# A graph layer on one core: a ring of tiles sorted by quarter, the last two tiles in two lots each, and two normalisations on ScalarE

## What was changed

The ring's dimensions change from (place, quarter part, column) to (part, place, column). The places of a wrapped pair then lie at a constant step, and one matmul takes both tiles in every pair; where the pair wraps, the second tile's columns come first in PSUM. The place of x at the start moves to the last part of places 3 and 4. Tile 63 comes in lots of (1024, 1024) columns instead of (512, 512, 512, 256, 256). Tiles 60 and 61 are normalised by ScalarE, with a shift that GpSimd computes, instead of by VectorE, and the moments of tile 62 are taken after the last turn.

```diff
-    LOTS = {TILES - 2: (1024, 1024), TILES - 1: (512, 512, 512, 256, 256)}
+    LOTS = {TILES - 2: (1024, 1024), TILES - 1: (1024, 1024)}
...
-        ring = sb("ring", [P, RING, SPT, QUAD])
+        ring = sb("ring", [P, SPT, RING, QUAD])
...
-        x_sb = ring[:, RING - 1, :, :].rearrange("p s w -> p (s w)")[:, 0:XP * F].rearrange("p (m k) -> p m k", k=F)
+        x_sb = ring[:, SPT - 1, RING - 2:RING, :].rearrange("p i w -> p (i w)")[:, 0:XP * F].rearrange("p (m k) -> p m k", k=F)
...
         def lots(n):
-            place = ring[:, n % RING, :, :].rearrange("p s w -> p (s w)")
             at = 0
             for k, width in enumerate(LOTS[n]):
-                yield k, at, width, place[:, at * SPT:(at + width) * SPT].rearrange("p (s w) -> p s w", s=SPT)
+                yield k, at, width, ring[:, :, n % RING, at:at + width]
                 at += width
...
+            def tile_apply(t):                       # ScalarE, tiles 60 and 61
+                act.wait_ge(late_shift_ready, t + 1)
+                nc.scalar.activation(late_normed[:, t, :], late_ps[t][:, 0:F], ACT.Identity,
+                                     bias=late_shift[:, t:t + 1], scale=late_rstd[:, t:t + 1]
+                                     ).then_inc(late_applied, 1)
...
             def multiply_pair(i, chunk):
                 e = chunk % 2
-                first, second = 2 * i % RING, (2 * i + 1) % RING
-                at = slice(chunk * SQ, (chunk + 1) * SQ)
-                start, stop = chunk < 2, chunk >= CHUNKS - 2
-                if second > first:
-                    rows = ring[:, first:second + 1, :, at].rearrange("p i s w -> p (i s) w")
-                    return nc.tensor.matmul(acc[i % 2][e * F:(e + 1) * F, 0:2 * P], h[:, chunk, :], rows,
-                                            start=start, stop=stop)
-                nc.tensor.matmul(acc[i % 2][e * F:(e + 1) * F, 0:P], h[:, chunk, :], ring[:, first, :, at],
-                                 start=start, stop=stop)
-                return nc.tensor.matmul(spill[e * F:(e + 1) * F, 0:P], h[:, chunk, :], ring[:, second, :, at],
-                                        start=start, stop=stop)
+                low, high = sorted((2 * i % RING, (2 * i + 1) % RING))
+                rows = ring[:, :, low:high + 1:high - low, chunk * SQ:(chunk + 1) * SQ].rearrange("p s i w -> p i s w")
+                return nc.tensor.matmul(acc[i % 2][e * F:(e + 1) * F, 0:2 * P], h[:, chunk, :], rows,
+                                        start=(chunk < 2), stop=(chunk >= CHUNKS - 2))
...
                     elif (n, k) == (END, 1):         # VectorE, after each lot
                         row_shift(LAST - 1)
-                        tile_apply(0)
                     elif (n, k) == (END + 1, 0):
                         tile_moments(1)
-                    elif (n, k) == (END + 1, 1):
-                        tile_apply(1)
-                    elif (n, k) == (END + 1, 3):
-                        tile_moments(2)
+            tile_moments(2)
             tile_rstd(2)
             tile_apply(2)
...
-                elif n == RING - 1:                  # GpSimd, before a tile's loads
+                elif n == RING - 2:
                     pool.wait_ge(x_transposed, GROUPS)
...
+                pool.tensor_tensor(late_scaled[:, t:t + 1], late_moments[:, t, 0:1], late_rstd[:, t:t + 1],
+                                   ALU.mult).then_inc(late_scaled_ready, 1)
+                pool.wait_ge(late_scaled_ready, t + 1)
+                pool.tensor_tensor(late_shift[:, t:t + 1], late_scaled[:, t:t + 1], minus_one[:, t:t + 1],
+                                   ALU.mult).then_inc(late_shift_ready, 1)
```

More of the change, by code:

```diff
@@ L49, in gnn_residual_layernorm @@
     MAGIC = 0x5F3759DF - (1 << 31)
-    assert XP == 2 * SQ and CHUNKS == XP and SPT * QUAD >= XP * F
+    assert XP == 2 * SQ and CHUNKS == XP and 2 * QUAD >= XP * F
     assert all(sum(widths) == QUAD for widths in LOTS.values())
@@ L92, in gnn_residual_layernorm @@
         late_rstd = sb("late_rstd", [P, TPB])
+        late_scaled = sb("late_scaled", [P, POOLED])
+        late_shift = sb("late_shift", [P, POOLED])
+        minus_one = sb("minus_one", [P, POOLED])
         acc = [pb(f"acc{i}", [P, ROWS]) for i in range(2)]
@@ L97, in gnn_residual_layernorm @@
         h_ps = [pb(f"h_ps{g}", [P, GROUP * 2 * F]) for g in range(2)]
-        spill = h_ps[0]
         late_ps = [h_ps[0], h_ps[1], pb("late_ps0", [P, F]), pb("late_ps1", [P, F])]
@@ L129, in gnn_residual_layernorm @@
         late_rstd_ready = sem("late_rstd_ready")
+        late_scaled_ready = sem("late_scaled_ready")
+        late_shift_ready = sem("late_shift_ready")
+        late_applied = sem("late_applied")
         root_ready = sem("root_ready")
@@ L152, in gnn_residual_layernorm, with wraps @@
                 lot_turns[n, k] = max(lot_turns.values(), default=0) + SPT * width // TURN
-        def spills(i):
+        def wraps(i):
             return 2 * i % RING == RING - 1
@@ L170, in _ @@
             for t in range(TPB):
-                sp.wait_ge(late_normed_ready, t + 1)
+                if t < POOLED:
+                    sp.wait_ge(late_applied, t + 1)
+                else:
+                    sp.wait_ge(late_normed_ready, t - POOLED + 1)
                 sp.dma_start(out_tile[t], late_normed[:, t, :]).then_inc(last_stored, 16)
@@ L208, in _ @@
                     act.wait_ge(rows_ready, b - 1)
-                if spills(i):
-                    for half, bank in enumerate((acc[i % 2], spill)):
-                        nc.scalar.activation(sum_t[:, b % 2, (t + half) * P:(t + half + 1) * P], bank[:, 0:P],
+                if wraps(i):
+                    for half in range(2):
+                        nc.scalar.activation(sum_t[:, b % 2, (t + half) * P:(t + half + 1) * P],
+                                             acc[i % 2][:, (1 - half) * P:(2 - half) * P],
                                              ACT.Identity, bias=bias_col[:, 0:1]).then_inc(sum_left, 1)
@@ L227, in _ @@
                 elif t == 1 and b == LAST:
+                    tile_apply(0)
                     normalise(LAST - 1)
+                elif t == 2 and b == LAST:
+                    tile_apply(1)
         @block.tensor
@@ L307, in _ @@
                     if chunk == 1:
[L308 to L312, removed]
+                        for half in range(2):
+                            add_x(2 * i + half, acc[i % 2], (1 - half if wraps(i) else half) * P)
                     elif chunk == CHUNKS // 4 and t == 0 and b > 0:
@@ L322, in _ @@
                     for chunk in range(CHUNKS):
-                        last = multiply(n, chunk, ring[:, n % RING, :, chunk * SQ:(chunk + 1) * SQ])
+                        last = multiply(n, chunk, ring[:, :, n % RING, chunk * SQ:(chunk + 1) * SQ])
                         if chunk == 1:
@@ L395, in tile_apply @@
             def tile_apply(t):
[L396 to L399, removed]
+                dve.wait_ge(root_ready, (t - POOLED + 1) * (STEPS * 2 + 2))
                 nc.vector.tensor_scalar(late_normed[:, t, :], late_ps[t][:, 0:F], late_moments[:, t, 0:1],
@@ L409, in _ @@
                     dve.wait_ge(part_landed[n % RING][s], (n // RING + 1) * 16)
-                    turn(ring[:, n % RING, s, :].rearrange("p (c r) -> p c r", r=SQ)).then_inc(part_turned, 1)
+                    turn(ring[:, s, n % RING, :].rearrange("p (c r) -> p c r", r=SQ)).then_inc(part_turned, 1)
                 if b < BLOCKS - 2:
@@ L458, in load_part @@
                 pool.indirect_dma_start(
-                    ring[:, n % RING, s, :], None, adj_quarters,
+                    ring[:, s, n % RING, :], None, adj_quarters,
                     bass.IndirectOffsetOnAxis(ap=quarter[:, j:j + 1], axis=0),
@@ L470, in _ @@
             pool.memset(eps[:, :], EPS).then_inc(consts_zeroed, 1)
+            pool.memset(minus_one[:, :], -1.0).then_inc(rest_zeroed, 1)
             pool.wait_ge(consts_zeroed, 4)
@@ L498, in _ @@
                     pool.wait_ge(consts_ready, 1)
-                    pool.wait_ge(rest_zeroed, 2)
+                    pool.wait_ge(rest_zeroed, 3)
                     lot = 0
@@ L532, in _ @@
                                    ALU.pow).then_inc(late_rstd_ready, 1)
+                pool.wait_ge(late_rstd_ready, t + 1)
+                pool.tensor_tensor(late_scaled[:, t:t + 1], late_moments[:, t, 0:1], late_rstd[:, t:t + 1],
[3 more added lines that the diff above has]
+                                   ALU.mult).then_inc(late_shift_ready, 1)
 _INS = ['x', 'adj', 'L0_gnn_W', 'L0_gnn_b']
```

## The program it belongs to

```python
N, F = 8192, 64                     # x: (8192, 64), adj: (8192, 8192), all float32
h = x @ W
out = x + adj @ h + b
mean = out.mean(-1); var = out.var(-1)
return (out - mean) / sqrt(var + 1e-5)
```

## The kernel as it stood

| | |
|---|---|
| median of three runs | 670.89 us |
| the profiled execution, its own time | 670.71 us |
| its span in the trace | 668.9 us |
| TensorE (PE) busy | 547.1 us (82%), granted clock 0.923 on the mean |
| VectorE (DVE) busy | 607.5 us (91%) |
| ScalarE (ACT), GpSimd (POOL) busy | 47.2 us, 288.2 us |
| queue of the indirect DMAs | 268.45 MB, 96.7% of the 16 DMA engines' span |

### Profiler output for the unedited kernel

How to read it: one execution, slowest core, us unless ns; L and a number is a source line. 1 busy time by engine, 2 the same in 40 slices (tenths; PEclk the granted TensorE clock), 3 DMA queues, 4 the chain that set the end, 5 groups by cost and what they waited for, 6 DMA issues and landing times.

```text
span 668.9 us, 13015 instructions
## 1 busy us (share of the span) xinstructions
PE 547.1 (82%) x5952; PEld 438.6 (66%) x5952; DVE 607.5 (91%) x431; ACT 47.2 (7%) x143; POOL 288.2 (43%) x355
## 2 busy tenths in 40 slices
PE   4698896978969699686987958789695996998896
PEld 4665774655856467674665746566584674798896
DVE  3899999989999999899999989999998989989997
ACT  3400000000000000010010000000010000001010
POOL 7704445153452524544154451434525145357750
PEclk9987897998979989898997979989799897999898
DMA  9999999999999999999999999999999999999992
GB/s 357 421 422 422 421 418 420 421 421 420 420 421 421 421 420 421 421 419 422 421 416 423 420 420 421 419 422 416 421 412 424 420 411 422 411 422 420 416 395 72
DMA packets 41382, 273.50 MB, mean 409 GB/s; under 512 B 5488, under 2 KB 7408, under 8 KB 9456
## 3 DMA queue, kind: packets, MB, share of 16 engines
q0 software_dynamic: 38208, 268.45, 96.7%
q1 hardware_dynamic: 2880, 4.20, 1.8%
q10 hardware_dynamic: 240, 0.03, 0.0%
HBM read 270.57 MB, written 2.10 MB: 408 GB/s over the span
## 4 chain that ended last, share of the span: by engine, by line
PE 43%; DMA 37%; POOL 9%; DVE 7%; issue 4%; ACT 0%; POOLq 0%; DVEq 0%
DMA ring<-in_adj_dram,quarter 37%; PE acc L263 25%; POOL ring L458 8%; DVE ring L404 7%; PE acc L265 5%; PE h_ps L267 5%; PE rows_ps L290 4%; PE acc L272 3%; PE acc L281 1%; POOL quarter L452 0%; POOL rstd L484 0%; DVE slope L388 0%; PE late_ps L297 0%; PE h_ps L281 0%; PE h_ps L297 0%
## 5 line engine op out<-in xcount | busy, mean ns | idle before, releaser
L404 DVE STREAM_TRANSPOSE ring<-ring 128x2048 f32<-128x2048 f32 (+1 forms) x264 | 587.1, 2238 | 55.9 <-DMA ring<-in_adj_dram,quarter 54.9
L263 PE MATMUL acc<-ring,h 128*64 128x256 f32 x2816 | 342.7, 399 | 83.0 <-DVE ring L404 82.3
L458 POOL DMA_INDIRECT ring<-in_adj_dram,quarter x248 | 235.0, 948 | 346.8 <-PE acc L263 224.2
L263 PEld LDWEIGHTS acc<-ring,h 128*64 128x64 f32 x2816 | 231.3, 145 | 176.4 <-issue 92.0
L265 PE MATMUL acc<-ring,h 128*64 128x128 f32 x768 | 87.7, 282 | 18.4 <-DVE ring L404 18.4
L267 PE MATMUL h_ps<-ring,h 128*64 128x128 f32 x768 | 86.8, 279 | 0.0
L265 PEld LDWEIGHTS acc<-ring,h 128*64 128x64 f32 x768 | 59.5, 140 | 21.2 <-issue 16.0
L272 PE MATMUL acc<-ring,h 128*64 128x128 f32 x1024 | 61.2, 278 | 4.8 <-DVE ring L404 4.8
L272 PEld LDWEIGHTS acc<-ring,h 128*64 128x64 f32 x1024 | 58.5, 140 | 6.0 <-issue 4.3
L267 PEld LDWEIGHTS h_ps<-ring,h 128*64 128x64 f32 x768 | 60.7, 142 | 0.0
L214 ACT ACTIVATE sum_t<-acc,bias_col 128x256 f32<-128x256 f32 x22 | 10.4, 474 | 426.3 <-PE acc L263 377.6
(11 more groups left out here) (45 smaller groups left out, 65.3 us busy)
## 6 DMA issues: line engine op xcount, KB each, us to landing
ring<-in_adj_dram,quarter POOLq DMA_INDIRECT x248, 18.0
ring<-in_x_dram SPq DMA_DIRECT2D x1, 2048.0 KB, 8.3
out_dram<-normed SPq DMA_DIRECT2D x15, 128.0 KB, 7.7
ring<-in_adj_dram,piece POOLq DMA_INDIRECT x28, 24.6
out_dram<-late_normed SPq DMA_DIRECT2D x4, 32.0 KB, 2.5
w<-in_L_gnn_W_dram ACTq DMA_DIRECT2D x2, 16.0 KB, 6.3
bias_col<-in_L_gnn_b_dram ACTq DMA_DIRECT2D x1, 0.2 KB
```

The costliest lines, as they stand in the source:

```text
L263: return nc.tensor.matmul(acc[i % 2][e * F:(e + 1) * F, 0:2 * P], h[:, chunk, :], rows, start=start, stop=stop)
L404: return nc.vector.transpose(at, at)
L458: pool.indirect_dma_start(ring[:, n % RING, s, :], None, adj_quarters, bass.IndirectOffsetOnAxis(ap=quarter[:, j:j + 1], axis=0),).then_in ...
```

## Expected

The prediction took the stream of adj to bound the middle, and TensorE's unbroken multiplication from tile 61, with VectorE ahead of it, the end: 670.89 + 0 (pairing) + 0.25 (wait in tile 63) = 671.1 us, range 670.2 to 672.4 us.

## Timing with the edit

Run time stayed within half a per cent, down by 0.14%.

The changed kernel takes 669.9 us against 670.68 us for the kernel before (medians of 22 runs each, taken together). The recorded ratio of the runs is 0.9986, with a 95% interval of 0.998 to 0.9992 (the two medians alone give 0.9988). The profiled executions have spans of 668.1 and 668.9 us.

The account below looks back on a forecast made before the run.

Parts of the forecast that it names:

- I expect 0 us from the pairing: Wrapped pairs mid-run: one matmul costs TensorE the same per column as two, its time there being slack; 0 us.
- The end: From tile 61 on: TensorE waits some 0.25 us for VectorE to turn tile 63's second half; moved normalisations and statistics add nothing.
- The two terms: The forecast's sum: 0 us from the pairing mid-run and 0.25 us more from the wait in tile 63.
- With the same pattern of work also the same clock: TensorE in the paired multiplications: unchanged work pattern keeps the granted clock unchanged; part of the 0 us expected.
- The way to the other side: Strided operand or altered waits bring TensorE to tile 61 late or at half clock: 2 us more; slower by over 0.2%: 0.15.

## Review

### Why the prediction was wrong

It forecast 671.1 us, no measurable change, with a range from 670.2 us; 669.9 us was measured, 0.8 us faster than before and 0.3 us under the range. (In the comparison the kernel before took 670.68 us and not the 670.89 us that the forecast starts from, so 0.2 us of the miss is the starting point.)

**The main cause of the gain is instruction fetch.** The wrapped pairs as one matmul save TensorE 1536 instructions (matmuls and weight loads), and so six of the 46 packets of 16 KB that bring instructions in by the same transfer engines as adj. By the order in which the sixteen increments of each part of adj land, the packets go to eight of the sixteen engines in turn, and when a new round of eight begins the slowest engine, for which each part of adj waits, falls back by some 1.1 to 1.6 us. Before tile 61 the kernel before had five such late steps behind its first round, the changed kernel four (the fifth comes with the 41st packet, and it has 40). VectorE began the last turn of tile 61 at 636.13 us instead of 637.21, and from tile 61 on TensorE works almost without a wait to the end, so what the stream won there the kernel won. With the wrapped pairs split again, and all else as changed, tile 61 came at 637.23 us and the kernel took 671.32 us; with the pairs whole but six packets of idle matmuls added, 637.31 and 671.27 us; with every pair split, 28 more packets, 641.75 and 675.49 us. With only two packets added, tile 61 stayed at 636.12 us, but the 41st packet then came at 650.3 us, within tile 63: the last part of adj landed 1.12 us late, and the kernel took 670.93 us. So the gain is a matter of the count too: two packets more and it is gone. That the packets go in turns of eight is read from the landings; why it is eight was not tried, nor whether instructions of another engine would cost the same.

**The step that failed: "I expect 0 us from the pairing".** Its first half was right: the price per column of TensorE did not change (0.110 us for a record of 256 columns in either kind of pair, 547.1 and 546.7 us busy). But from a transfer share of 1.00 to 1.01 it was concluded that the stream's time was given. The share tells that the engines are busy; it does not tell what they carry, nor that one of the sixteen is behind. The profile page of before had the row: 46 packets on the instruction queue, and fewer instructions were in the diff. The Trainium skill, "Runtime: NRT & Kernel Launch", section "Instruction fetch mechanics", states that instructions are refilled in blocks of 16 KiB, 256 instructions; the trace agrees (16,384 bytes a packet, 64 bytes an instruction). It also says that the cost of crossing such a boundary is mostly hidden; for TensorE's own work that holds here (the same price per column with twice the instructions), for the stream of adj it does not, since every eighth block moved it by 1.1 us and more. The section "Why a DMA increments its semaphore by 16 and not by 1" of "DMA: Bandwidth & Descriptors" in the same Trainium skill says that the engines finish independently and that only the full sixteen mean that all data landed; the trace agrees, with eight increments 3 to 5 us ahead of the last in the middle of the run.

**The end was right, its number in part by luck.** A wait of some 0.25 us of TensorE for the second lot of tile 63 was forecast, from the pace of VectorE; 0.30 us was measured, and the end took 29.5 us instead of 29.2. Two errors of some 0.2 us cancelled: the statistics and the shift between the two lots took less than the 0.5 us estimated (some 0.2 us), and the second lot took 4.81 us instead of 4.59, mostly because its last part landed only at 657.08 us. With the small lots put back alone it took 29.3 us and the kernel 669.62 us. The normalisations on ScalarE and the later statistics cost nothing that the profile shows, as forecast. The two terms give the result: 1.09 us won less 0.3 us lost is 0.8 us.

**"With the same pattern of work also the same clock"** did not hold in detail, but cost nothing. Before, the granted clock was 0.73, 0.50 and 0.92 in three stretches of 2 us from 620 us on, at the start of tile 59; after, it was 1.00 from 614 to 642 us. Tile 59's slow start was made up before tile 61 came in.

**The way to the other side** that the prediction named, TensorE coming to tile 61 late or after half clock, did not set the time of any run. It came nearest with two packets of idle instructions added: tile 60 began at a clock of 0.56 to 0.58 and tile 61 started 0.9 us late, but TensorE still waited 0.39 us for the last parts of adj.

### What to carry to other kernels

In a kernel that waits for its transfers all the way, count the instructions too: each of TensorE's was 64 bytes here that the same engines had to bring in, and a saving in instructions shortened the stream although TensorE had slack. Follow such a cost to the last transfer, not to a point before it: a late step that is gone at tile 61 can come back in tile 63. Read a saturated transfer share as an average: look at part 3 of the profile page for who else uses the engines, and at the times between landings for steps. Behind the last transfer, compare lot by lot when each is turned and when the next engine wants it; there the estimate came within 0.05 us, in part because two errors cancelled.

### What the runs showed of the hardware that was not expected

- The packets of TensorE's instructions take about 1.08 us each and, as the landings read, go through eight transfer engines in turn; the other eight run up to 6 us ahead of the slowest. In the changed kernel one, three, five and eight of the sixteen increments lagged after 9, 11, 13 and 16 packets, and one again after 17.
- The cost comes in steps: two more packets left tile 61 at 636.12 us, six moved it to 637.23 and 637.31 us. With the two more, the step came behind the 41st packet at 650.3 us: one part of adj landed 0.04 us later than in the changed kernel, the next one 1.14 us later.
- Waits of TensorE of about the same length ended differently. With two packets added, it stood idle for 2.68 us and went on at a granted clock of 1.00, then idle for 2.60 us and went on at 0.56. In the changed kernel waits of 2.86 and 3.07 us were both followed by 1.00.
